# A chunked selective scan with a quantised feed-forward gate: load order, decay slots and PSUM banks rearranged

### Which function is being tuned?

```python
xn = layernorm(x)
# branch 1: selective scan ("mamba")
x_in, z = split(xn @ W_in)                         # 256 channels each
x_conv = silu(causal_conv4(x_in) + conv_b)
Bm, Cm = split(x_conv @ W_x)                       # 16 + 16
dt = softplus(x_conv @ W_dt + b_dt)
A = -exp(A_log)
h[t] = exp(dt[t][:, None] * A) * h[t-1] + (dt[t] * x_conv[t])[:, None] * Bm[t]   # 256 x 16
y[t] = sum_n h[t][:, n] * Cm[t][n] + x_conv[t] * D
s = (y * silu(z)) @ W_out
# branch 2: block-quantised linear layers (blocks of 32, 3 mantissa bits)
g = silu(bq(gelu(bq(xn) @ bq(w_fc).T + b_fc)) @ bq(w_proj).T + b_proj)
out = x + s * g
```

### What does the change do?

The second half of x is the first large load on ScalarE's DMA queue (after the small one of the bias rows), ahead of `wt`, and `wd` moves there from the other queue. The Silu table load follows the copies of `xnT`. The biases `b_fc` and `b_proj` are read as one f32 row by a one-row matmul; before they were split into three bf16 parts on GpSimd. GpSimd quantises x's activations. `weighed` has 16 slots, in the memory of the scanned states `hs`, and `decay` has 4. The product `first_x` goes; ScalarE makes `aneg` and, with its scale operand, `first`. `lefts` and `ham` lie in PSUM. Own decays have four banks, C has one. On TensorE the rows of B come after `AFTER`, the feed-forward matmuls after the first 8 states. On VectorE the `weigh_out` steps come later, and the product of silu(z) and C ahead of the last scan. State 13 joins the sum in its own layout, and not through the turned sum.

```diff
-OWN_STATES = (0, 1, 2, 3, 4, 14, 15)
+
+C_PAIRS = ((0, 1), (2, 3), (4,), (14, 15))
+OWN_STATES = tuple(n for pair in C_PAIRS for n in pair)
...
-E_SLOTS, W_SLOTS = 3, 6
-LEFT_A_DVE, LEFT_A_PE, LEFT_B_DVE = 12, 9, 5
-WP_DVE, WP_PE, C_DVE = 7, 5, 1
-HID_DVE = 4
-SKIP_ACT, HQ_ACT, Z_PE = 6, 9, 4
-C_ACT = {4: 2, 8: 3}
+
+TURNED = NS - 3
+E_SLOTS = 4
+LEFT_A_DVE, LEFT_B_DVE = 13, 6
+WP_PE, WP_DVE = 3, 7
+HID_DVE = 3
+WEIGH_OUT = {4: 0, 5: 1, 7: 2, 8: 3, 9: 4, 14: 14}
+GELU_ACT, SKIP_ACT, HQ_ACT = 3, 9, 14
+C_ACT = {4: 0, 8: 1, 10: 2, 13: 3}
...
-        weighed = sb("weighed", [P, W_SLOTS, TB * DI])
...
+        weighed = hs[:, :, :, :].rearrange("p n h t -> p n (h t)")
...
-        Y_T, Y, Z, CSZ = 1, 1, 4, 3
+        LEFT = (3, 4)
+        DECAY_BANK = (6, 0, 2, 3)
+        C_BANK = 7
+        Y_T, Y, Z, CSZ = 1, 1, 4, 6
         O = (4, 0)
+
+        lefts = [ps[:, bank, T:T + NS].rearrange("p (h n) -> p h n", h=NH) for bank in (1, 4)]
+        ham = ps[:, 1, T + 2 * NS:T + 2 * NS + TB * HID // QB]
...
             sp.dma_start(xt[:, 0:TB, :], x_v[0]).then_inc(ld_x[0], 16)
             sp.dma_start(wa[:, :], wa_d).then_inc(ld_wa, 16)
-            sp.dma_start(wd[:, :], wd_d).then_inc(ld_wd, 16)
             sp.dma_start(wf[:, :], wf_d).then_inc(ld_wf, 16)
-            sp.dma_start(rows_f[:, :], rows_f_d.broadcast_to([BIAS, f_width])).then_inc(ld_rows_f, 16)
             sp.dma_start(wp[:, :], wp_d).then_inc(ld_wp, 16)
             sp.dma_start(wz[:, :], wz_d).then_inc(ld_wz, 16)
...
-            pool.wait_ge(ld_rows_f, 16)
-            for q in range(SPLIT):
-                rest = slice(0, BIAS - 32 * q)
-                if q:
-                    pool.wait_ge(s_part, q)
-                    pool.tensor_tensor(rows_f[rest, :], rows_f[rest, :], rows_p[rest, :], ALU.subtract).then_inc(s_rest, 1)
-                    pool.wait_ge(s_rest, q)
-                pool.tensor_copy(rows_p[rest, :], rows_f[rest, :]).then_inc(s_part, 1)
-
...
+            pool.wait_ge(ld_wf, 16)
+            quantise(0, wf)
+            pool.wait_ge(s_xn, 2 * TB)
+            pool.wait_ge(s_xmg, 1)
+            pool.tensor_tensor(blocks(xsum[:, :]), blocks(own_xn), spread(xmg[:, :]), ALU.add).then_inc(s_xsum, 1)
+            pool.wait_ge(s_xsum, 1)
+            pool.tensor_tensor(blocks(flat(xq[:, :, :])), blocks(xsum[:, :]), spread(xmg[:, :]),
+                               ALU.subtract).then_inc(s_xq, 1)
+            pool.wait_ge(ld_wp, 16)
+            quantise(1, wp)
...
             act.dma_start(rows[:, :], rows_d).then_inc(ld_rows, 16)
+            act.dma_start(xt[:, TB:2 * TB, :], x_v[1]).then_inc(ld_x[1], 16)
             act.dma_start(wt[:, :], wt_d).then_inc(ld_wt, 16)
-            act.dma_start(xt[:, TB:2 * TB, :], x_v[1]).then_inc(ld_x[1], 16)
+            act.dma_start(wd[:, :], wd_d).then_inc(ld_wd, 16)
             act.wait_ge(s_eps, 1)
             act.activation(eps[:, 1:2], eps[:, 0:1], ACT.Sqrt).then_inc(s_warm, 1)
             for h in range(2):
                 act.wait_ge(s_var, h + 1)
                 act.activation(std[:, h * TB:(h + 1) * TB], mv[:, h * TB:(h + 1) * TB, 1], ACT.Sqrt,
                                bias=eps[:, 0:1]).then_inc(s_std, 1)
-            act.activation(eps[:, 2:3], eps[:, 0:1], ACT.Silu).then_inc(s_warm, 1)
             for h in range(2):
                 act.wait_ge(p_xnT, h + 1)
                 act.activation(xnT[:, PAD + h * T:PAD + (h + 1) * T], ps[:, XN_T, h * T:(h + 1) * T],
                                ACT.Copy).then_inc(s_xnT, 1)
+            act.activation(eps[:, 2:3], eps[:, 0:1], ACT.Silu).then_inc(s_warm, 1)
...
-            act.wait_ge(s_first_x, 1)
-            act.activation(first[:, :, :], first_x[:, :, :], ACT.Exp).then_inc(s_first, 1)
+            act.activation(aneg[:, :], aexp[:, :], ACT.Copy, scale=-1.0).then_inc(s_aneg, 1)
+            act.wait_ge(s_aneg, 1)
             act.wait_ge(s_dts, NH)
-            act.wait_ge(s_aneg, 1)
+            for j in range(NH):
+                act.activation(first[:, j, :], aneg[:, :], ACT.Exp, scale=dts[:, j, 0:1]).then_inc(s_first, 1)
...
-            act.wait_ge(s_c_rows, 1)
-            own_decay(0)
-            act.wait_ge(s_left, 1)
-            own_decay(1)
-            act.wait_ge(s_weighed, NS)
-            copy_c(0)
-            act.wait_ge(s_decay, NS)
-            copy_c(1)
-            act.wait_ge(p_fc, TB)
-            for k in range(TB):
-                act.activation(hid[:, k, :], ps[:, FC[k], :], ACT.Gelu).then_inc(s_hid, 1)
-            act.wait_ge(s_hid, TB)
-            for n in range(2, NS):
+                if q:
+                    act.wait_ge(s_hc, OWN_STATES.index(pair[0]))
+                act.activation(halves(ps[:, C_BANK, :])[:, 0:len(pair), :], c_all[:, pair[0]:pair[-1] + 1, :],
+                               ACT.Copy).then_inc(s_c, 1)
+
+
+            for n, (left_by, count) in enumerate(((s_c_rows, 1), (s_decay, NS), (s_weighed, NS), (s_lefts, 1))):
+                act.wait_ge(left_by, count)
+                own_decay(n)
+            for n in range(len(DECAY_BANK), NS):
+                if n == GELU_ACT + 1:
+                    act.wait_ge(p_fc, TB)
+                    for k in range(TB):
+                        act.activation(hid[:, k, :], ps[:, FC[k], :], ACT.Gelu).then_inc(s_hid, 1)
+                    act.wait_ge(s_hid, TB)
                 own_decay(n)
                 if n in C_ACT:
-                    q = C_ACT[n]
-                    act.wait_ge(s_hc, 2 * q - 2)
-                    copy_c(q)
+                    copy_c(C_ACT[n])
...
-            def variance(h):
+
+            def stats(h):
                 v.wait_ge(ld_x[h], 16)
                 for k in range(h * TB, (h + 1) * TB):
                     link(v.bn_stats(stat[:, k, :], xt[:, k, :]))
+
+            def variance(h):
...
+            stats(0)
             variance(0)
+            stats(1)
             normalise(0)
             variance(1)
             normalise(1)
...
             v.wait_ge(ld_wa, 16)
             v.wait_ge(p_in, 1)
-            tap(0, 0)
+            for back in range(TAPS):
+                tap(0, back)
+            v.wait_ge(ld_wf, 16)
+            weight_steps(0, wf)
+            v.wait_ge(p_in, 2)
+            for back in range(TAPS):
+                tap(1, back)
+            v.wait_ge(s_xn, 2 * TB)
+            link(largest(xam[:, :], own_xn))
             linked()
...
-            v.wait_ge(ld_wf, 16)
-            link(largest(wam[:, 0, :], wf[:, :]))
-            linked()
-            link(power(wam[:, 0, :]))
-            linked()
-            rounder(wam[:, 0, :], wmg[:, 0, :]).then_inc(s_wmg, 1)
-            link(v.tensor_tensor(blocks(xsum[:, :]), blocks(own_xn), spread(xmg[:, :]), ALU.add))
-            linked()
-            v.tensor_tensor(blocks(flat(xq[:, :, :])), blocks(xsum[:, :]), spread(xmg[:, :]),
-                            ALU.subtract).then_inc(s_xq, 1)
-
-            v.wait_ge(p_b, 1)
-            v.tensor_copy(b_rows[:, :], ps[:, B_ROWS, 0:T]).then_inc(s_b_rows, 1)
+            rounder(xam[:, :], xmg[:, :]).then_inc(s_xmg, 1)
+            v.wait_ge(ld_wp, 16)
+            weight_steps(1, wp)
+
...
             v.wait_ge(p_wqT, 1)
             v.wait_ge(p_xqT, 1)
             v.tensor_copy(wqT[:, 0, :], ps[:, FFN_T, :].bitcast(BF16)[:, 0:HID]).then_inc(s_wqT, 1)
             v.tensor_copy(flat(xqT[:, :, :]), ps[:, FFN_T, :].bitcast(BF16)[:, HID:HID + TB * P]).then_inc(s_xqT, 1)
-
-            v.wait_ge(s_aexp, 1)
-            v.tensor_scalar(aneg[:, :], aexp[:, :], -1.0, None, ALU.mult).then_inc(s_aneg, 1)
+            v.wait_ge(p_b, 1)
+            v.tensor_copy(b_rows[:, :], ps[:, B_ROWS, 0:T]).then_inc(s_b_rows, 1)
...
                 v.wait_ge(s_decay, n + 1)
-                if n >= W_SLOTS:
-                    v.wait_ge(p_state, n - W_SLOTS + 1)
-                v.tensor_tensor(weighed[:, n % W_SLOTS, :], decay[:, n % E_SLOTS, :], ps[:, DTU, :],
+                v.tensor_tensor(weighed[:, n, :], decay[:, n % E_SLOTS, :], ps[:, DTU, :],
                                 ALU.mult).then_inc(s_weighed, 1)
...
             for n in range(NS):
                 weigh(n)
                 if n == 0:
-                    v.wait_ge(s_dts, NH)
-                    v.wait_ge(s_aneg, 1)
-                    v.tensor_tensor(first_x[:, :, :], dts[:, :, 0:1].broadcast_to([P, NH, NS]),
-                                    aneg[:, :].unsqueeze(1).broadcast_to([P, NH, NS]), ALU.mult).then_inc(s_first_x, 1)
-                if n == C_DVE:
                     v.wait_ge(p_c, 1)
...
-                v.tensor_tensor(lefts[:, :, n], ps[:, LEFT[g], 0:NH * GROUP].rearrange("p (h n) -> p h n", h=NH),
+                v.wait_ge(s_first, NH)
+                v.tensor_tensor(lefts[g], ps[:, LEFT[g], 0:NH * GROUP].rearrange("p (h n) -> p h n", h=NH),
                                 first[:, :, n], ALU.mult).then_inc(s_lefts, 1)

...
+            carried(0, slice(0, GROUP // 2))
             for n in range(LAST):
```

(162 more changed lines are left out.)

75 lines of the change are left out of this document (24 added, 51 removed).

### What did one profiled run look like?

The page is one execution under the profiler, slowest core; times in us unless marked ns, Lnnn a source line. Parts: engine busy times, 40 slices in busy tenths (PEclk is TensorE's granted clock), DMA queues, the critical chain, the costliest instruction groups (busy, mean ns, idle before and its releaser), DMA issues.

```text
span 81.6 us, 1155 instructions; the slowest of 8 cores (79.3 to 81.6 us)
## 1 busy us (share of the span) xinstructions
PE 54.4 (67%) x253; PEld 33.8 (41%) x254; DVE 57.5 (70%) x106; ACT 41.6 (51%) x70; POOL 47.4 (58%) x42
## 2 busy tenths in 40 slices
PE   1971000999999808899997993065309899975950
PEld 0230000788888602143434432053107558844640
DVE  2250035297888099993699894999799899998340
ACT  0710009014584963488199999596043766672000
POOL 4502308870063889999999990000399999990000
PEclk9999555559999997599999999755555555999999
DMA  0959970000001555555555530000000000000002
GB/s 1 121 157 311 283 207 21 0 0 0 4 0 37 191 193 200 191 189 189 192 191 191 193 115 0 0 0 0 0 4 0 0 0 8 0 0 0 0 0 64
DMA packets 6168, 6.64 MB, mean 81 GB/s; under 512 B 433, under 2 KB 5426, under 8 KB 6162
## 3 DMA queue, kind: packets, MB, share of 16 engines
q1 hardware_dynamic: 5600, 6.11, 22.6%
q10 hardware_dynamic: 562, 0.46, 3.8%
HBM read 2.25 MB, written 0.13 MB: 29 GB/s over the span
## 4 chain that ended last, share of the span: by engine, by line
PE 38%; DVE 15%; issue 14%; ACT 13%; DMA 11%; POOLq 3%; ACTq 1%; DVEq 1%; POOL 1%
DMA xt<-x_seq 11%; PE ps L783 11%; PE ps L709 5%; ACT ps L409 5%; DVE hs L637 4%; POOLq L89 3%; DVE hs L644 2%; PE ps L729 2%; PE ps L740 2%; PE ps L749 2%; PE ps L766 2%; PE ps L817 2%; PE ps L704 2%; ACT L431 2%; ACT L366 2%
## 5 line engine op out<-in xcount | busy, mean ns | idle before, releaser
L637 DVE TENSOR_TENSOR_SCAN hs<-ps,dbu 128x512 f32<-128x512 f32 x16 | 18.7, 1208 | 2.3 <-ACT ps L409 1.2
L338 POOL TENSOR_TENSOR dbu<-dtu,b_all 128x1024 f32<-128x1024 f32 x8 | 18.5, 2360 | 0.3 <-POOL dtu L332 0.3
L783 PE MATMUL ps<-weighed,lead_b 128*8 128x256 f32 x64 | 15.2, 392 | 2.6 <-DVE weighed L587 2.6
L817 PE MATMUL ps<-ident,hs 128*128 128x128 f32 x56 | 12.2, 364 | 6.5 <-DVE hs L644 5.1
L409 ACT ACTIVATE ps<-dts,aneg 128x510 f32<-128x510 f32 x16 | 10.7, 683 | 6.8 <-DVE hs L637 6.8
L395 ACT ACTIVATE decay<-ps,aexp 128x512 f32<-128x512 f32 x16 | 10.0, 686 | 5.6 <-DVE weighed L587 5.2
L817 PEld LDWEIGHTS ps<-ident,hs 128*128 128x128 f32 x56 | 8.3, 184 | 9.9 <-issue 9.7
L352 POOL TENSOR_TENSOR hs<-hs,c_all 128x512 f32<-128x512 f32 x9 | 11.1, 1278 | 0.0
L783 PEld LDWEIGHTS ps<-weighed,lead_b 128*8 128x8 f32 x64 | 5.5, 91 | 11.2 <-issue 4.4
L587 DVE TENSOR_TENSOR weighed<-decay,ps 128x512 f32<-128x512 f32 x16 | 9.9, 674 | 0.0
L343 POOL TENSOR_TENSOR hsum<-hid,hmg 128x1024 f32<-128x1024 f32 x1 | 1.9, 1910 | 9.5 <-DVE hmg L505 9.5
(11 more groups left out here) (127 smaller groups left out, 98.0 us busy)
## 6 DMA issues: line engine op xcount, KB each, us to landing
b_all<-b_rows SPq DMA_DIRECT2D x16, 128.0 KB
c_all<-c_rows SPq DMA_DIRECT2D x16, 128.0 KB
wd_s<-wd SPq DMA_DIRECT2D x1, 528.0 KB, 8.9
wt_s<-wt ACTq DMA_DIRECT2D x1, 256.0 KB, 5.7
wf_s<-wf SPq DMA_DIRECT2D x1, 256.0 KB, 9.2
wp_s<-wp SPq DMA_DIRECT2D x1, 256.0 KB, 9.4
wz_s<-wz SPq DMA_DIRECT2D x1, 256.0 KB, 8.5
rows_f_s<-rows_f SPq DMA_DIRECT2D x1, 240.0 KB, 9.3
```

The source lines that it names most:

```text
L338: pool.tensor_tensor(dbu[:, n, :, :], dtu[:, :, :].unsqueeze(1).broadcast_to([P, 2, NH, T]), b_all[:, n, :].unsqueeze(2).broadcast_to([P, ...
L637: v.tensor_tensor_scan(flat(hs[:, n, :, :]), ps[:, DECAY_BANK[n % len(DECAY_BANK)], :], flat(dbu[:, n, :, :]), 0.0, ALU.mult, ALU.add).the ...
L783: mm = pe.matmul(ps[0:GROUP, STATE[g], 0:DI], lead_b[:, a, n * GROUP:(n + 1) * GROUP], weighed[:, n % W_SLOTS, a * DI:(a + 1) * DI], start ...
L817: mm = pe.matmul(ps[:, Y_T, at:at + P], src[:, j, a * P:(a + 1) * P], ident[:, :], is_transpose=True, start=first and at == 0, stop=last, ...
```

### How fast was the old version?

| what | value |
|---|---|
| time, median of 3 runs | 83.95 us (83.52 to 84.57) |
| time of the profiled execution | 83.21 us |
| its span on the slowest core | 81.6 us (79.3 to 81.6 over the cores) |
| busy: PE / VectorE / ScalarE / GpSimd | 54.4 / 57.5 / 41.6 / 47.4 us |
| granted TensorE clock, 14 to 21 us / 21 to 30 / 30 to 42 / 42 to 52 | 0.71 / 1.00 / 0.86 / 1.00 |
| granted TensorE clock, 52 to 60 us / 60 to 71 / 71 to 82 | 0.51 / 0.58 / 1.00 |
| first own scan starts / first `yg` multiply starts | 46.90 / 76.72 us |
| chain that ended last, by engine | PE 38%, VectorE 15%, issue 14%, ScalarE 13%, DMA 11% |
| the DMA of x's second half in that chain | 11% |

### What happened to the run time?

Faster: a run takes 11.9% less time than it did.

| | before | after |
|---|---|---|
| time, median of 10 runs each | 84.0 us (83.22 to 84.57) | 74.1 us (73.04 to 74.43) |
| profiled execution, span of its slowest core | 81.6 us | 72.7 us (67.1 to 72.7 over the cores) |
| ratio after / before | | 0.881, 95% interval 0.8753 to 0.8866 |

The change makes the kernel 12% faster. The predicted 72.8 us is 1.3 us under the median, inside the range of 69.8 to 77.5. In a part of the executions the cores of one die show a lower granted clock than the others and the time is some per cent longer; the ratios in this text are of executions without this, except in two runs, the one with wt ahead of x again (one such execution of six) and the one with the first feed-forward matmuls moved back (none of six).

A forecast was written before the change was run, and what follows sets the result against it. The prediction took three successive stages to be bounded by order and waits, not by one engine's total work: 83.95 - 5.2 (front) - 4.2 (weighing) - 1.8 (scans and tail) = 72.8 us, range 69.8 to 77.5.

The forecast's parts named there:

- Front: Up to the convolution: with x first on both queues, the convolution starts some 5.2 us earlier, of 7 us between two bounds.
- Weighing: Weighing of 16 decays: aneg, first_x and a wait leave VectorE, 5.35 us in all, of which 4.2 us were taken.
- a wait of 2.03 us: In the weighing, VectorE stood 2.03 us behind TensorE, put down to the 6 slots; this was to go.
- deduction of 1.15 us for ScalarE: In the weighing, 5.35 us was cut to 4.2, since ScalarE still needs 16 Exps and now makes aneg and first.
- the ring of 6 slots: In the weighing, 6 slots were said to make VectorE stand 2.03 us behind TensorE; their removal was to save that.
- Scans and tail: From the scans to the end: stalls go, f32 biases cost TensorE more, 1.8 us saved; the scans themselves stay.
- a stall of 1.25 us: In scans and tail, a 1.25 us stall was to go, with four banks ahead and Gelu after them.
- the 1.31 us before yg: At the tail, part of this 1.31 us was to go, the product with silu(z) being done before the last scan.
- the f32 biases: Counted against the saving in scans and tail: they cost TensorE more than bf16 did; no separate size given.
- The strongest way to the other side: Late wt leaves the front 2 us gain; half-clock state matmuls add 8 us before scan 8; about 87 us. Slower: chance 0.03.

### Why was the prediction right, and where it was wrong?

The main cause of the 9.9 us is that the first scan starts 11.31 us earlier (46.90 to 35.59 us on the slowest core): 4.64 us from the front, 6.67 us from the weighing stage. At the tail 2.4 us are given back. The prediction had 5.2, 4.2 and another 1.8 saved; its total of 11.2 us was near the measured one partly by luck, because the errors of two terms went opposite ways: 2.5 us too little in the weighing, 4.2 us too much at the tail.

**Front, predicted 5.2, measured 4.64: right in the main.** The step said that x's second half, which arrived at 11.31 us, held up ScalarE's copy of the first half of xnT, and that a later wt and TensorE's clock would take back part. All of it is in the rows: x at 6.74 us, the copy at 8.66 us, wk 1.33 us later than before, the eight matmuls 3.62 us instead of 2.96. It left out ScalarE's load of the Silu table, which stood between x and that copy before (12.55 to 13.83 us), and it did not see that VectorE's steps for xn would grow from 0.60 to 1.64 us beside GpSimd's multiply for wk. The two nearly cancel: from x to the convolution it was 4.57 us before and is 4.50 us after. In the kernel before, x ahead of wt (with the Silu table load behind the copies) made 84.83 us into 80.51 us. In the changed kernel, wt put ahead of x again moved the convolution by only 1.84 us, as x then arrived at 8.97 us and not at 11.31. Of the large loads issued with it, only wd and the spread bias rows stand elsewhere than before, off the other queue; neither was moved by itself. The Trainium skill, DMA: Bandwidth & Descriptors, section "Queues, rings and completion order", says that each DMA engine takes turns between the queues it has work for, a packet at a time, and works off one queue's descriptors in order. The traces agree: x's 128 KB took 9.2 us behind wt on its queue and 4.4 us ahead of it with the other loads of the kernel before, 6.9 and 5.0 us with those of the changed kernel.

**Weighing, predicted 4.2, measured 6.67: the term too small, and one of its parts read wrongly.** It was made of VectorE's steps for aneg and first_x and of a wait of 2.03 us, 5.35 us less a deduction of 1.15 us for ScalarE. VectorE's rows give the 6.67 us nearly whole: without aneg 1.12 us, without first_x 2.04, without the wait 2.03, and 1.40 for the step that adds the carried state, together 6.59. So the deduction was not due, as no weighing step waits for ScalarE in the kernel after, and the carried state had no term. The wait was put down to the ring of 6 slots, but in the kernel before VectorE stood there for TensorE to turn the weights of the feed-forward projection (the copy of wqT at 39.39 us), which TensorE does after the first feed-forward matmuls and six states; the ring held up no step. What removed the wait was the move of the feed-forward matmuls, which was named but not priced: with them behind state 0 again, VectorE stood 4.21 us at that copy, the first scan started 3.99 us later and the kernel took 78.16 us against 83.76 us of the kernel before, a ratio of 0.9371 where the whole change has 0.881. It works only with the slots: with the wait of a ring of 6 put back, VectorE stood 6.45 us behind those matmuls, and the time was 82.06 us against 84.83 us of the kernel before. Since the two parts need each other, their costs don't add up to the 6.67 us. The step that adds the carried state took 1.57 us before and 0.17 after. With this step's second input back in SBUF and aneg and first_x back on VectorE, the kernel took 75.27 us against 83.76 us of the kernel before, and the step took 1.93 us, while aneg and first_x, in a pause of GpSimd, fell to 0.17 and 0.19 us. So the price that the prediction read for aneg and first_x (1.21 and 2.11 us) was mostly a wait for GpSimd. The Trainium skill, SBUF — State Buffer, section "Who interferes with whom", says that a VectorE instruction with two SBUF inputs contends with a GpSimd instruction that reads SBUF for a shared port pair, which is an exclusive lock. The trace agrees: 1.57, 1.93 and 2.42 us beside a running multiply in three kernels, 0.17 us with one input in PSUM, beside the same multiply.

**Scans and tail, predicted 1.8 saved, measured 2.4 lost: wrong on the slowest core.** From the first scan to the end of the span, the slowest core took 34.7 us before and 37.1 us after; the prediction saw a stall of 1.25 us and a part of the 1.31 us before yg go, less the f32 biases. The stall is gone, but the wait before yg grew to 5.45 us. The step took the product of silu(z) and C ahead of the last scan for a gain at yg, and VectorE was indeed done at 62.48 us; but it then waited for TensorE. What failed is the assumption that TensorE keeps up. It stands 1.79 us for hqT, which ScalarE copies only after the own decay of state 14, does the projection, and then has 8 turned sums left. At a mean clock of 0.64 they take 5.70 us, on a core of the same execution at 1.00 3.73 us; that core went from its first scan to the end in 33.6 us (33.47 to 67.1), which is 1.1 us less than before, of the 1.8 forecast. A second core took 33.6 us too, the other six 35.6 to 37.1, where all eight took 34.7 to 34.9 before. So the stage did save where TensorE kept its clock, and the tail at the lower clock took more than that back on the others. With four of the sums ahead of the projection, the time was 71.05 us against 84.83 us, 4.2 us better than the changed kernel by the ratios, the slowest core's tail matmuls ran at 1.00, and seven of eight cores took 33.6 us for the stage. Before, TensorE had the half clock in the same place (a mean of 0.58 from 60 to 71 us), but there GpSimd, not TensorE, set the pace of the sums. The f32 biases, named as a cost, are visible too: the first feed-forward matmuls took from 34.13 to 37.81 us, and 32.07 to 33.96 before, but TensorE then finished state 15 just as VectorE needed it (a wait of 0.15 us).

**The strongest way to the other side** (a late wt and state matmuls at half clock, 87 us) didn't happen. Parts of it did: wt came later and the states 8 to 15 ran partly at the lower clock, 9.47 us for 32 matmuls on the slowest core where two cores of the same execution needed 7.07 us.

Open: what makes TensorE's clock fall in the tail was not varied by itself. In the profiled execution the five cores that paused 1.79 us for hqT needed 5.33 to 5.71 us for the 32 matmuls, the three that paused 0.76, 0.92 and 0.81 us needed 3.78, 4.72 and 3.73. But with the first feed-forward matmuls moved back behind state 0, and the tail in the order of the changed kernel, four cores that paused 1.79 us needed 3.66 us, and a fifth 5.88 us. So the pause alone does not bring it on, and what does stays open. That filling the pause kept the clock up is argued from one order alone.

### What carries over to other kernels?

Read the place of an engine's work, not only its length: moving matmuls that nobody needs yet behind those that the next stage waits for brought about 4 us here, and needed deeper buffers only because of that move. When a wait is priced, read which instruction it stands before: the 2.03 us here belonged to a copy, and not to the ring beside it. Before an early stage is shortened, look for the engine with the most unfinished work at the end and give it that work while it waits; here more cores then kept their clock. A tiny VectorE step that takes over 1 us beside a GpSimd instruction is to be read as a wait: put one input in PSUM, or move the step into GpSimd's pause.

### What did the runs show of the hardware that was not expected?

- A VectorE step on 8 numbers per partition, both inputs in SBUF, took 1.57 to 2.42 us beside GpSimd's 2.36 us multiplies, and 0.17 us with one input in PSUM. It ends with the multiply that is running: with both inputs in SBUF again, GpSimd's eight multiplies ran from 26.36 to 44.91 us, so by even division (an estimate) one ended near 35.6 and one near 42.6 us, and the two steps beside them, 1.93 and 0.49 us long, ended at 35.71 and 42.64 us.
- Within one execution of one program the cores differ by 5.6 us (67.1 to 72.7 us), and 3.0 us of it arise between the scans of states 10 to 14 and the turning of yT, where the granted clock for the 32 matmuls was 1.00 on the fastest core and 0.64 on the slowest. The mean clock over the span (0.919 and 0.859) orders the cores less well: one at 0.928 spanned 71.0 us.
- A 128 KB load took 9.2 or 4.4 us from issue to landing, according to whether a 256 KB load stood ahead of it in the same queue, and 6.9 or 5.0 us with other loads on the second queue.
- A pause of TensorE of 1.79 us ahead of 32 matmuls was followed by 5.33 to 5.71 us for them on five cores of one kernel, and by 3.66 us on four of five cores of another.
